# Two-layer decoder on one core: a hand-written tail, context copies on ScalarE alone, turning of the identity in the first waits, and split semaphores for the first loads

## The chip, the cores and the metric

The kernel runs on one core of a Trainium2 chip, as one program. Its time is the device time of one execution in microseconds (us). TensorE's matmuls (PE) and their weight loads (PEld), VectorE (DVE), ScalarE (ACT), GpSimd (POOL) and SyncE (SP) each have a queue of instructions of their own, run it in order, and wait for one another by semaphores. Transfers (DMA) are issued from a queue and land on their own.

## The reference

The input x has 32 batches of 56 tokens and 128 channels; the context has 1500 rows of 128 channels for each batch. All arithmetic is in f32.

```
x = layernorm(x + self_attention(x, 16 heads))
x = layernorm(x + softmax(x @ ctx.T / sqrt(128) + mask * NEG) @ ctx)      # first cross-attention
x = layernorm(x + fp8(x) @ Wf.T + bias)                                   # FFN
q, k, v = (gelu(x @ W1 + b1) @ W2 + b2 for three sets of weights)
x = layernorm(x + layernorm(tril(q @ k.T / scale) @ v) * ln_w + ln_b)
q, k, v = x @ Wq + bq, ctx @ Wk + bk, ctx @ Wv + bv
x = layernorm(x + softmax(q @ k.T / sqrt(128)) @ v)                       # second cross-attention
two of eight experts by their logits x @ wg.T + bg, weights = softmax of the two
out = layernorm(x + sum over the two of weight * (silu(x @ Wgate.T) * (x @ Wup.T)) @ Wdown.T)
```

## The kernel before

A tile is two batches, 112 token rows set out on 128 partitions, so there are T = 16 tiles. "Turning" means a transpose, done by TensorE as a matmul against the identity (`ident`, in the constants `kc`).

**Self-attention.** `step_a(r, u)` runs the tiles as a pipeline (`pipeline`), one tick a tile: turn x (L630), copy it out of the accumulator (ScalarE, L961 and L963), project queries, keys and values (L592, L595, L597), scores (L636), maximum and difference (VectorE, L1161 and L1172), exponential, turning and values, projection (`proj_w`, L654). SyncE issues the loads ahead of it in this order: constants (`w_k`), `qkv_w`, `proj_w`, two columns of biases, two broadcast rows of biases. All but the constants signal the semaphore `w_a`; TensorE, VectorE, ScalarE and POOL each wait for all six of them before their first use of any.

**The tile loop.** `fused(s)` runs for s = 0 to T + 3 and works on five tiles at a time: t = s in the first cross-attention, c = s - 1 in FFN and the MLP attention, d = s - 2 in the second cross-attention up to its probabilities, x = s - 3 in its values, the residual and LN6, and e = s - 4 in routing. Its instructions for each engine stand in the order of the text of `fused`, so this text is the order of the work. In the last four steps (s = T to T + 3) fewer and fewer of the five are live, and `if live(...)` drops the rest.

- The context of a tile is turned in six blocks (`context`, L541), two batches by three thirds of 500 columns, into accumulator banks 3, 4 and 5 in turn. `copy_context` takes them into `ctxT`: ScalarE blocks 0, 2, 3 and 5 (through its helper `copy`, L920), VectorE blocks 1 and 4 (L1129), both from bank 4. Block 4 can only be turned when block 1 has been copied.
- Scores go by thirds into banks 0 to 2 (L547), the second cross-attention's maximum is one reduction over all three (L1331), followed by two small operations that add the bias (`largest`, L1358 and L1360), the exponential (ScalarE, L1055), the turning of the probabilities (L672), their copies, and the values (L684), which VectorE divides (L1341). TensorE turns that (L788), multiplies it by the value weights (L813), VectorE adds the residual (L1369), LN6 gives X (L1218), which is turned (L863) for the logits (L717, L1314).
- In the MLP attention x3 (LN3, L1218) is turned (L774), goes through the hidden layer (L780), Gelu (L1033, with its table load, and one back to the exponential's, L1036), the second layer (L802, L810), scores and their mask (L824, L1383), values (L835), LN4 and LN5, which gives x4; x4 is turned (L735) for the second cross-attention's keys (L750, L751). A layer norm is statistics on VectorE, the power -0.5 on POOL (L447), and the normal on VectorE.

**Routing.** Tiles are routed in groups, `CHOICES = [(0, 4), (4, 4), (8, 4), (12, 3), (15, 1)]` (first tile, width). For a group `choose` ranks the eight experts and picks two (L1254 to L1264), TensorE counts (L703 to L705), VectorE finds each row's slot (`read_number`, `difference`, `place_rows`: L1270 to L1283) and the weights (`weigh`, L1289 to L1293), and POOL scatters the rows to their slots in memory, two indirect DMAs a tile (`scatter`, L455). A table of blocks and experts follows on VectorE (L1448 to L1463), then 35 expert blocks (`step_e`, the first turn of rows at L882). The expert weights are turned in 24 groups of four (`moe`, L697), copied by ScalarE (L916).

## Time and profile before

| | |
|---|---|
| median of 3 runs | 642.21 us (641.95 to 643.75) |
| the profiled execution | 642.77 us; its span in the trace 640.8 us, so 1.97 us lie around it |
| TensorE's mean granted clock | 0.951 of full speed |
| busy: PE, PEld | 562.8 us (88%), 429.6 us (67%) |
| busy: DVE, ACT, POOL | 402.9 us (63%), 352.8 us (55%), 186.6 us (29%) |
| the chain that ended last | PE 69%, DVE 11%, DMA 6%, issue 6%, ACT 3%, POOL 3% |
| stages in the span | self-attention from 4.9, tile loop to about 449, last four steps and routing to 511.6, expert blocks and output to the end |

A row of the timeline gives the start, the duration, the engine, the line of the kernel, what is written and read, and in brackets how long the engine had been idle and which event ended that. A matmul's f32 operands make several instructions, so "x48" stands for 24 matmuls of the program. The weight load (PEld) runs beside the matmul before it. Ends of matmuls are modelled, so a busy PE may contain short holes.

### The profile page before, as it was taken

The numbers are of one execution on the slowest core, as the hardware profiler recorded it, in microseconds if no ns is written. First come the engines' busy times: TensorE is split into PE (matmuls) and PEld (weight loads), VectorE is DVE, ScalarE is ACT, GpSimd is POOL, SyncE is SP. The second block draws the span as 40 slices with busy tenths as digits, with TensorE's granted clock in tenths as the row PEclk, the third lists the DMA queues.
The fourth block names the chain that finished last, engine by engine and source line by source line (L and its number), as shares of the span: only waits on it lengthen the run. The fifth ranks groups of instructions, "written<-read, shape, count | busy, mean of one in ns | idle before, by whom it ended". The sixth has DMA issues, their size and how long they took to land.

```text
span 640.8 us, 15073 instructions
## 1 busy us (share of the span) xinstructions
PE 562.8 (88%) x5237; PEld 429.6 (67%) x5238; DVE 402.9 (63%) x1249; ACT 352.8 (55%) x709; POOL 186.6 (29%) x354
## 2 busy tenths in 40 slices
PE   4899889878999999999999999998777499999930
PEld 2666556665677667766776776676546399999930
DVE  3899975444676567876667875678535544554535
ACT  2566555457557656665666566556413655656603
POOL 3033221120222122133323232323231424344332
PEclk9899999889999999999999999999867889999985
DMA  4699952122235524642563365230414111111132
GB/s 101 170 291 295 219 146 49 49 49 49 63 84 145 122 68 103 145 105 60 145 153 90 65 153 149 72 89 9 115 43 141 42 35 47 45 49 45 45 124 82
DMA packets 30727, 64.93 MB, mean 101 GB/s; under 512 B 5556, under 2 KB 16572, under 8 KB 30668
## 3 DMA queue, kind: packets, MB, share of 16 engines
q1 hardware_dynamic: 28244, 59.61, 36.5%
q0 software_dynamic: 2144, 4.43, 2.6%
q8 instruction: 36, 0.59, 0.4%
q14 instruction: 23, 0.19, 0.1%
q10 hardware_dynamic: 280, 0.11, 0.1%
HBM read 50.36 MB, written 13.78 MB: 100 GB/s over the span
## 4 chain that ended last, share of the span: by engine, by line
PE 69%; DVE 11%; DMA 6%; issue 6%; ACT 3%; POOL 3%; SPq 1%; POOLq 0%; DVEq 0%; ACTq 0%
PE ps L684 12%; PE ps L547 12%; PE ps L889 10%; PE ps L672 7%; PE ps L541 5%; PE ps L896 5%; DMA t<-in_x 4%; PE ps L780 2%; PE ps L636 2%; PE ps L611 2%; PE ps L583 2%; PE ps L748 1%; POOL rstd L447 1%; PE ps L802 1%; PE ps L810 1%
## 5 line engine op out<-in xcount | busy, mean ns | idle before, releaser
L447 POOL TENSOR_TENSOR rstd<-vare,minus_half 128x1 f32<-128x1 f32 x80 | 44.2, 552 | 228.5 <-DVE vare L1213 227.6
L547 PE MATMUL ps<-ctxT,t 128*64 128x500 f32 x384 | 99.0, 608 | 2.6 <-DVE ctxT L1129 1.5
L684 PE MATMUL ps<-ring,PT 125*64 125x128 f32 x1536 | 94.2, 277 | 0.0
L684 PEld LDWEIGHTS ps<-ring,PT 125*64 125x64 f32 x1536 | 84.5, 138 | 2.8 <-issue 0.8
L889 PE MATMUL ps<-ctxT 128*128 128x128 f32 x560 | 70.7, 281 | 0.0
L889 PEld LDWEIGHTS ps<-ctxT 128*128 128x128 f32 x560 | 67.0, 196 | 0.5
L672 PEld LDWEIGHTS ps<-kc,P 128*125 128x125 f32 x384 | 49.6, 202 | 20.0 <-issue 16.1
L672 PE MATMUL ps<-kc,P 128*125 128x128 f32 x384 | 58.4, 300 | 3.6 <-ACT P L1024 2.3
L920 ACT ACTIVATE PT<-ps 125x512 f32<-125x512 f32 x64 | 37.9, 594 | 41.9 <-PE ps L672 41.9
L1087 ACT ACTIVATE ctxT<-ring 128x512 f32 x70 | 40.1, 621 | 35.0 <-PE ps L889 31.2
L1331 DVE TENSOR_REDUCE small<-ps 128x1 f32<-128x1500 f32 x16 | 27.5, 1720 | 41.7 <-PE ps L547 41.6
L541 PE MATMUL ps<-kc,ring 125*128 125x125 f32 x384 | 51.6, 276 | 0.7 <-DVE ctxT L1129 0.5
L1478 DVE TENSOR_TENSOR ctxT<-ctxT,ps 128x512 f32<-128x512 f32 x35 | 24.1, 688 | 38.1 <-PE ps L889 34.1
L541 PEld LDWEIGHTS ps<-kc,ring 125*128 125x128 f32 x384 | 42.0, 143 | 6.6 <-DVE ctxT L1129 4.1
L1135 DVE CUSTOM_DVE_ANT_0 P<-ps,P 128x1500 f32<-128x1500 f32 x16 | 27.5, 1720 | 29.3 <-PE ps L547 29.3
L920 ACT ACTIVATE ctxT<-ps 128x500 f32<-128x500 f32 x64 | 35.8, 587 | 18.1 <-PE ps L541 18.1
L920 ACT ACTIVATE t<-ps 128x128 f32<-128x128 f32 (+2 forms) x51 | 16.9, 332 | 47.5 <-PE ps L738 26.6
L510 POOL DMA_INDIRECT expert_out<-ctxT,place x35 | 34.4, 983 | 15.9 <-issue 14.5
L455 POOL DMA_INDIRECT routed<-sent,slot x32 | 32.0, 1000 | 20.8 <-issue 16.2
L896 PE MATMUL ps<-wdown,ctxT 128*128 x280 | 37.1, 275 | 0.7 <-DVE ctxT L1483 0.7
L547 PEld LDWEIGHTS ps<-ctxT,t 128*64 128x64 f32 x384 | 20.9, 137 | 24.0 <-DVE ctxT L1129 10.9
L896 PEld LDWEIGHTS ps<-wdown,ctxT 128*128 128x128 f32 x280 | 34.1, 192 | 0.9 <-issue 0.9
(237 smaller groups left out, 1080.6 us busy)
## 6 DMA issues: line engine op xcount, KB each, us to landing
ring<-in_ctx SPq DMA_DIRECT2D x16, 1344.0 KB
P<-mask_scaled SPq DMA_DIRECT2D x32, 375.0 KB, 5.6
routed<-zeros SPq DMA_DIRECT2D x4, 1950.0 KB, 15.2
ring<-in_ctx SPq DMA_DIRECT2D x16, 156.0 KB
ctxT<-routed SPq DMA_DIRECT2D x35, 65.0 KB, 1.8
wdown<-in_L_ffn_Wdown SPq DMA_DIRECT2D x4, 512.0 KB, 4.3
ring<-expert_out SPq DMA_DIRECT2D x3, 512.0 KB
t<-in_x SPq DMA_DIRECT2D x28, 28.0 KB
```

Source lines behind the costliest of these rows:

```text
L447: nc.gpsimd.tensor_tensor(rstd[:, v:v + 1], vare[:, v:v + 1], minus_half[:], ALU.pow).then_inc(LN[k]["rs"], 1)
L455: nc.gpsimd.indirect_dma_start(routed, bass.IndirectOffsetOnAxis(slot[:, k, t:t + 1], 0), sent[k][:, t, :], None).then_inc(RS["scattered"] ...
L510: nc.gpsimd.indirect_dma_start(expert_out, bass.IndirectOffsetOnAxis(place[:, n:n + 1], 0), yblk[:, n, :], None).then_inc(block_st[n], 16)
L541: m = nc.tensor.transpose(ps[:, 3 + n % 3, SP * c:SP * (c + 1)], ctx_in[t % RING][0:SP, SC * b + 4 * third + c, :], ident[0:SP, 0:SP])
L547: m = nc.tensor.matmul(ps[HALF * b:HALF * (b + 1), third, 0:4 * SP], q[:, HALF * b:HALF * (b + 1)], ctxT[:, (t + 2) % RINGT, b, 4 * SP * t ...
L672: m = nc.tensor.transpose(ps[0:SP, 3 + n, 128 * c:128 * (c + 1)], src[:, w:w + SP], ident)
L684: m = nc.tensor.matmul(acc[HALF * b:HALF * (b + 1), :], PT[0:SP, c, HALF * b:HALF * (b + 1)], ctx_in[t % RING][0:SP, SC * b + c, :], start ...
L889: m = nc.tensor.matmul(ps[:, 1 + w, 128 * c:128 * (c + 1)], wblk[:, u % 2, w, 128 * c:128 * (c + 1)], xblkT[:, u % 2, :], start=True, stop ...
L896: m = nc.tensor.matmul(ps[:, 4, 0:128], hiddenT[:, (u - 1) % 2, 128 * c:128 * (c + 1)], wdown[:, bass.ds(e, 1), c, :].rearrange("p e d -> ...
L920: nc.scalar.activation(dst, src, ACT.Identity, **more).then_inc(done, 1)
L1087: ins = nc.scalar.activation(wblk[:, (u - 1) % 2, n, :], w[:, bass.ds(e, 1), :, :].rearrange("p e c h -> p (e c h)"), ACT.Identity)
L1135: nc.vector.tensor_tensor_reduce(P[0][:].rearrange("p (n w) -> p n w", n=3), ps[:, 0:3, 0:4 * SP], P[0][:].rearrange("p (n w) -> p n w", n ...
```

## The change

1. **Context copies.** For t > 0 ScalarE copies all six blocks, in order; VectorE's two are gone from the loop. Tile 0 is as before.
2. **The tail.** `STEPS` is now range(0, T): the loop runs for s = 0 to T - 1, and the four steps s = T to T + 3 are written out for TensorE, ScalarE, VectorE and POOL as straight code, in another order. The second cross-attention of tiles 14 and 15 takes its maximum by third (`top`, into `tops`), with `largest` over the three; the hidden layer, scores and values of different tiles alternate; the Gelu table is loaded ahead of x3's turn and the exponential's table behind the two copies of the second layer. Two accumulators have a place of their own for the last tile or two (`P_OV_LAST`, `P_PV2_LAST`). Groups are now of 4, 4, 4, 2, 1 and 1 tiles; `choose` is cut into `rank_experts` and `pick`, and `difference` may come ahead of `read_number`. The groups of expert weights and the scatters are spread otherwise.
3. **Turning of the identity.** TensorE turns `ident` ten times behind the wait for the constants, and eight times in each of the first four ticks, into bank 4, which nobody reads.
4. **Semaphores.** `qkv_w` signals `w_q`, the two bias columns, now issued ahead of `proj_w`, signal `w_b`, `proj_w` and the two rows `w_a`. TensorE waits for `w_q` at the first projection and for `w_a` at the first use of `proj_w`; ScalarE and VectorE wait for `w_b`, POOL for `w_a`.

The core of the diff:

```diff
-        CHOICES = [(0, 4), (4, 4), (8, 4), (12, 3), (15, 1)]
+        CHOICES = [(0, 4), (4, 4), (8, 4), (12, 2), (14, 1), (15, 1)]
...
-        W_A, W_C, Z_ALL = 16 * 6, 16 * 26, 16 * (T // U + 2)
-        STEPS = range(0, T + 4)
+        W_A, W_C, Z_ALL = 16 * 3, 16 * 26, 16 * (T // U + 2)
+        STEPS = range(0, T)
...
-                        pe.wait_ge(w_a, W_A)
+                        pe.wait_ge(w_q, 16)
...
+                if isinstance(r, int) and r == 0:
+                    keep_busy(8)
...
+            pe.wait_ge(w_k, 16)
+            keep_busy(10)
             pipeline(pe, step_a, 4, 2)
...
-                    copy_context(t, 0)
-                    copy_context(t, 2)
-                    copy_context(t, 3)
-                    copy_context(t, 5)
+                    for n in range(6):
+                        copy_context(t, n)
...
-                if live(t) and live(t + 1) and s >= 2:
-                    copy_context(t + 1, 1)
...
-                if live(t) and live(t + 1):
-                    copy_context(t + 1, 4)
```

New on TensorE, with what the tail calls, cut to its first half and its end:

```diff
+            def keep_busy(n):
+
+                for _ in range(n):
+                    nc.tensor.transpose(ps[:, 4, 0:128], ident, ident)
...
+            values_of(YS, T13, 0)
+            pe.wait_ge(CS["x3"], T15 + 1)
+            pe.wait_ge(YS["qT"], 2 * T14 + 2)
+            nc.tensor.transpose(P_X3T, X3, ident).then_inc(CS["xt"], 1)
+            values_of(YS, T13, 1)
+            pe.wait_ge(CS["xT"], T15 + 1)
+            for n in range(3):
+                m = nc.tensor.matmul(P_H[:, 128 * n:128 * (n + 1)], w1[:, n, :], X3T, start=True, stop=True)
+            m.then_inc(CS["h"], 1)
+            values_of(YS, T13, 2)
...
+            values_of(YS, T15, 0)
+            row_turned(T14)
+            values_of(YS, T15, 1)
+            logit(T14)
+            values_of(YS, T15, 2)
+            moe(EX)
...
+            counting(4)
+            for n in range(EX + 1, EX + 3):
+                moe(n)
+            row_turned(T15)
+            for n in range(EX + 3, EX + 5):
+                moe(n)
+            logit(T15)
+            for n in range(EX + 5, EX + 8):
+                moe(n)
+            counting(5)
```

New on VectorE, the maximum by third, and the middle of its tail:

```diff
+            def top(t, third):
+                if third == 2:
+                    dve.wait_ge(YS["s"], t + 1)
+                else:
+                    dve.wait_ge(YS["third"], 2 * (t - T14) + third + 1)
+                nc.vector.tensor_reduce(tops[:, t - T14, third:third + 1], ps[:, third, 0:4 * SP], AX.X, ALU.max).then_inc(YS["top"], 1)
...
+            logit(T13)
+            choose(3)
+            for third in range(3):
+                top(T15, third)
+            largest(T15)
+            difference(3)
+            outer(T14)
+            read_number(3)
+            place_rows(3)
+            residual(T14)
...
+            logit(T14)
+            rank_experts(4)
+            outer(T15)
+            pick(4)
+            residual(T15)
```

**ScalarE, one step of the loop**, from the copy of the row for the logits (its second row the copy of that X) to the copy of the turned rows. Before:

```order
L920 ACTIVATE t_1<-ps 128x128
L920 ACTIVATE sent<-sent 128x128
L920 ACTIVATE ctxT<-ps 128x500 x4
L920 ACTIVATE t_0<-ps 128x384
L988 ACTIVATE odds<-logit_gap 128x4
```

Now:

```order
L1055 ACTIVATE t_1<-ps 128x128
L1055 ACTIVATE sent<-sent 128x128
L1055 ACTIVATE ctxT<-ps 128x500 x6
L1055 ACTIVATE t_0<-ps 128x384
L1123 ACTIVATE odds<-logit_gap 128x4
```

Six context blocks stand in a row where four stood; what is around them is unchanged.

**TensorE, the start of the tail**, from the turns of the FFN's and the second cross-attention's inputs: the FFN, the key side, the values of tile 13 (`ring,PT`), scores (`ctxT,t_1`), the turn of x3 (`kc,x`) and the hidden layer (`x,w`). Before:

```order
L735 MATMUL ps<-kc,sent 128x128
L748 MATMUL ps<-wf,t_0 128x128
L750 MATMUL ps<-t_0,xwl 128x128
L751 MATMUL ps<-cols,t_0 128x1
L684 MATMUL ps<-ring,PT 64x128 x24
L547 MATMUL ps<-ctxT,t_1 64x500 x2
L774 MATMUL ps<-kc,x 128x128
L547 MATMUL ps<-ctxT,t_1 64x500 x2
L780 MATMUL ps<-x,w 128x128 x3
L788 MATMUL ps<-kc,t_1 128x128
L547 MATMUL ps<-ctxT,t_1 64x500 x2
```

Now:

```order
L916 MATMUL ps<-kc,sent 128x128
L919 MATMUL ps<-wf,t_0 128x128
L902 MATMUL ps<-t_0,xwl 128x128
L903 MATMUL ps<-cols,t_0 128x1
L721 MATMUL ps<-ring,PT 64x128 x8
L924 MATMUL ps<-kc,x 128x128
L721 MATMUL ps<-ring,PT 64x128 x8
L928 MATMUL ps<-x,w 128x128 x3
L721 MATMUL ps<-ring,PT 64x128 x8
L907 MATMUL ps<-ctxT,t_1 64x500 x2
L936 MATMUL ps<-t_0,w 128x128 x2
L938 MATMUL ps<-w,t_0 128x128
```

The turn of x3 stood behind all 24 matmuls of values and a third of scores; it stands behind 8 of the values now, and the hidden layer behind 16.

**POOL, the end of routing**, the rows around its scatters (`routed<-sent,slot`, two a tile) and the powers of the layer norms. Before:

```order
L447 TENSOR_TENSOR rstd<-vare,minus_half 128x1
L492 TENSOR_TENSOR t_1<-sent,rows 128x128
L455 DMA routed<-sent,slot 15872x130 x4
L447 TENSOR_TENSOR rstd<-vare,minus_half 128x1
L455 DMA routed<-sent,slot 15872x130 x2
L447 TENSOR_TENSOR rstd<-vare,minus_half 128x1
L455 DMA routed<-sent,slot 15872x130 x8
```

Now:

```order
L452 TENSOR_TENSOR rstd<-vare,minus_half 128x1 x2
L516 TENSOR_TENSOR t_1<-sent,rows 128x128
L460 DMA routed<-sent,slot 15872x130 x6
L452 TENSOR_TENSOR rstd<-vare,minus_half 128x1
L460 DMA routed<-sent,slot 15872x130 x2
L452 TENSOR_TENSOR rstd<-vare,minus_half 128x1
L460 DMA routed<-sent,slot 15872x130 x6
```

Of the eight scatters behind the last layer norm six are left, and two of these wait for the last group's weights, as before; the six of tiles 9 to 11 stand together.

## Rows read from the trace of the kernel before

**Rows 1.** Busy time by stretches: span, each engine's us (instructions), PEclk, DMA share, GB/s

```profile
160.00:440.00 280.00, 279.25 (x2608) 197.71 (x2608) 195.94 (x631) 172.97 (x347) 80.08 (x145) 1.00 0.43 104
440.00:520.00 80.00, 56.75 (x447) 44.90 (x447) 40.19 (x156) 32.75 (x71) 24.89 (x35) 0.81 0.25 70
```

**Rows 2.** Timeline of the start: start, us, engine, line, operation [idle before <-releaser]

```profile
3.62 0.35 POOL L417 COPY sent<-kc 128x16 f32<-128x16 f32 x2 [1.60 <-DMA kc<-shape_constants]
...
4.92 0.45 PE L630 MATMUL ps<-kc,t 128*128 128x128 f32 x1 [4.92 <-DMA t<-in_x]
...
5.65 0.35 ACT L963 ACTIVATE PT<-ps 128x224 f32<-128x224 f32 x1
...
7.35 0.77 PE L592 MATMUL ps<-t,qkv_w 128*128 128x128 f32 x2 [1.98 <-DMA rows<-in_L_attn_proj_b]
```

**Rows 3.** Waits, 160 to 440: engine, line waited for: us in total, times, longest

```profile
PEld ps L541 <- DVE ctxT L1129: 3.5, 13, 0.5
```

**Rows 4.** Timeline, context copies: the first two steps, and one from 336.7

```profile
123.61 0.64 PE L547 MATMUL ps<-ctxT,t 128*64 128x500 f32 x2 [0.26 <-DVE ctxT L1129]
...
143.82 1.06 PE L547 MATMUL ps<-ctxT,t 128*64 128x500 f32 x4 [1.22 <-DVE ctxT L1129]
...
336.68 0.59 ACT L920 ACTIVATE ctxT<-ps 128x500 f32<-128x500 f32 x1
...
337.26 0.67 DVE L1129 COPY ctxT<-ps 128x500 f32<-128x500 f32 x1
...
337.55 1.07 ACT L920 ACTIVATE ctxT<-ps 128x500 f32<-128x500 f32 x2 [0.28 <-PE ps L541]
...
339.80 0.22 PEld L547 LDWEIGHTS ps<-ctxT,t 128*64 128x64 f32 x4 [0.62 <-DVE ctxT L1129]
```

**Rows 5.** Timeline of the tail, first part, to the last tile's x4

```profile
452.51 3.94 PE L684 MATMUL ps<-ring,PT 125*64 125x128 f32 x48
...
453.76 0.35 DVE L1218 TENSOR_SCALAR x<-res,mv,rstd 128x128 f32<-128x128 f32 x1 [0.77 <-POOL rstd L447]
...
457.23 0.33 PE L774 MATMUL ps<-kc,x 128*128 128x128 f32 x1
...
460.56 1.72 DVE L1331 TENSOR_REDUCE small<-ps 128x1 f32<-128x1500 f32 x1 [2.44 <-PE ps L547]
...
470.11 0.45 PE L735 MATMUL ps<-kc,sent 128*128 128x128 f32 x1 [1.70 <-DVE sent L1218]
```

**Rows 6.** Timeline of the tail, second part, to the last logit

```profile
476.68 1.72 DVE L1331 TENSOR_REDUCE small<-ps 128x1 f32<-128x1500 f32 x1 [6.64 <-PE ps L547]
...
479.36 0.35 DVE L1341 TENSOR_SCALAR t<-ps,small 128x128 f32<-128x128 f32 x1 [0.89 <-DVE small L1337]
...
486.29 2.84 PE L684 MATMUL ps<-ring,PT 125*64 125x128 f32 x48
...
490.40 0.35 DVE L1341 TENSOR_SCALAR t<-ps,small 128x128 f32<-128x128 f32 x1
...
491.97 3.42 PE L697 MATMUL ps<-kc,ring 128*128 128x128 f32 x16
...
494.01 0.35 DVE L1218 TENSOR_SCALAR sent<-res,mv,rstd 128x128 f32<-128x128 f32 x1 [0.21 <-POOL rstd L447]
...
497.01 0.16 DVE L1314 TENSOR_TENSOR route<-ps,bg 128x8 f32<-128x8 f32 x1
```

**Rows 7.** Busy time by stretches, the choice of experts for tiles 12 to 14

```profile
486.60:490.20 3.60, 2.53 (x48) 2.29 (x42) 3.12 (x12) 0.00 (x0) 0.00 (x0) 1.00 0.66 185
```

**Rows 8.** Timeline of the tail, third part, to the first expert block

```profile
502.69 0.16 DVE L1293 TENSOR_TENSOR sent<-sent,odds 128x1 f32<-128x1 f32 x1
...
506.79 0.95 POOL L455 DMA_INDIRECT routed<-sent,slot  x1 [0.30 <-issue]
...
506.83 0.17 DVE L1463 TENSOR_SCALAR block_expert<-P 1x35 int32<-1x35 f32 x1
...
511.58 0.45 PE L882 MATMUL ps<-kc,ctxT 128*128 128x128 f32 x1 [6.54 <-DMA ctxT<-routed]
```

More of the change, by code:

```diff
@@ L754, in fused @@
                         moe(n)
-                if s == T + 1:
-                    pe.wait_ge(YS["qT"], 2 * d + 2)
-                    pe.wait_ge(YS["p"], d)
-                    for third in range(3):
-                        scores(YS, q2T, d, third)
                 if live(x):
@@ L874, in step_e @@
+            for n in range(EX + 1, EX + 3):
[7 more added lines that the diff above has]
+            counting(5)
+            for n in range(EX + 8, 3 * EX):
+                moe(n)
             def step_e(r, u):
@@ new lines, in _ @@
+            act.wait_ge(TR["pe"], T + 2)
+            copy(tr[0].rearrange("p n c -> p (n c)")[:, 0:256], P_TR[:, 0:256], TR["act"])
+            exponential(2)
+            key_side(T14)
+            nc.scalar.activation(act_nudge[:], minus_half[:], ACT.Gelu)
+            act.wait_ge(CS["xt"], T15 + 1)
+            act.wait_ge(CS["h"], T15)
+            copy(X3T, P_X3T, CS["xT"])
+            act.wait_ge(CS["h"], T15 + 1)
+            act.wait_ge(CS["w2m"], T15)
+            for n, bias in enumerate((B1Q, B1K, B1V)):
+                ins = nc.scalar.activation(hid[:, n, :], P_H[:, 128 * n:128 * (n + 1)], ACT.Gelu, bias=cols[:, bias:bias + 1])
@@ L1079, in _ @@
+            row_turned(T14)
+            copy(sent[1][:, T14, 0:C], X[:, T14, :], RS["x2"])
+            outer(T15)
+            exponential(4)
+            for n in range(EX, EX + 3):
+                copy_moe(n)
+            row_turned(T15)
+            copy(sent[1][:, T15, 0:C], X[:, T15, :], RS["x2"])
+            for n in range(EX + 3, EX + 8):
+                copy_moe(n)
+            exponential(5)
+            for n in range(EX + 8, 3 * EX):
+                copy_moe(n)
             act.wait_ge(RS["table"], 1)
```

326 lines of the change are left out of this document (259 added, 67 removed).

## The prediction, made before the changed kernel was run

> **What bounds the kernel now.** The busy time by stretches comes first. In the tile loop TensorE is busy for 279.25 of 280 us at the granted clock 1.00 [rows 1]: what doesn't come off TensorE's own stream is worth nothing there, and any wait inside that stream is. From 440 to 520 it is busy for 56.75 of 80 us at a mean clock of 0.81 [rows 1]; no engine is full there, so the chain of dependent steps is what counts. The two levels being 1.2 and 2.4 GHz, a mean of 0.81 is 0.38 of the stretch at the lower one, some 30 us. The timeline of the start shows what the first matmuls wait for [rows 2], the table of waits with one step's timeline the wait for the context copies [rows 3, 4], the timeline of the tail the order of its links [rows 5 to 8]. All durations are of the profiled execution, 642.77 us.
>
> **A, the start: -0.2.** The first projection starts at 7.35, released by a row of biases that it doesn't read; its input x was copied by 6.00 (5.65 + 0.35) [rows 2]. With a semaphore of its own for the first weights 1.35 us of wait go. What takes their place is the added turning of the identity: ten turns from about 3.6, when the constants are there [rows 2]. Sixteen turns took 3.42 us in a stretch at the lower clock [rows 6], 0.21 each, so the ten end at about 5.7 and x's own turn, at 4.92 before [rows 2], comes 0.8 later; eight more, 1.7 us, stand ahead of the projection, which so starts at about 7.7, 0.3 later than before. If TensorE's clock has risen by then, the matmuls behind it get back about 0.5. Hence -0.2. From below: the whole wait goes, -1.35. From above: one tick's eight turns at the lower clock uncovered, +1.7. In the three later ticks the turns lie beside VectorE's maximum and difference, so I cost them at nothing; without that cover each tick would pay 1.0 at the higher clock (the last sixteen-turn rate halved). ScalarE and VectorE now wait for two bias columns alone, issued ahead of the projection's second weights; POOL still waits for the rows, and nothing on the path waits for POOL there.
>
> **B, the context copies: -3.9.** Two of six blocks of each tile move from VectorE to ScalarE. VectorE's copy of block 1 runs from 337.26 to 337.93, and TensorE's turning of block 4 into that bank waits for it, 3.5 us in 13 waits, 0.27 each [rows 3, 4]. ScalarE starts block 0 at 336.68, and a pair takes 1.07 where one takes 0.59, so the pitch is 0.48 [rows 4]; block 1 would end at 336.68 + 0.48 + 0.59 = 337.75, 0.18 earlier. 13 x 0.18 = 2.4. In the first two steps, where the copy stood elsewhere in VectorE's order, TensorE waits 0.26 and 1.22 for it [rows 4]: 1.5 together. From above -1.5: the 13 waits are of the weight load's queue, and TensorE reads busy throughout [rows 1], so they may be hidden already. From below -5.0: all of both. I take 3.9, since a modelled busy time doesn't show a short hole and the load's wait does. The end of the six copies is the other check: block 4 is read by the scores at 339.80, behind VectorE's copy [rows 4]; ScalarE's fifth would end at 336.68 + 4 x 0.48 + 0.59 = 339.19, or when its turn allows, and VectorE's 0.67 us twice a step are free.
>
> **C, the tail: -8.0**, in four pieces.
> *Up to the last x4 (470.11): -3.1.* The normalised x3 of tile 15 is there at 454.11, but its turn comes at 457.23, behind 48 matmuls of values from 452.51 and a third of scores [rows 5]. Now it stands behind a third of the values, 452.51 + 3.94/3 = 453.83, so it goes at about 454.3: -2.9. The second third of values then stands ahead of the hidden layer, +0.4. The maximum over 1500 scores, 1.72 us at 460.56 [rows 5], no longer stands in one piece ahead of the masked product: -0.6 of it. Bounds -4.4 and -1.8: without the last two gains and with the values at the higher clock, or with all of 1.72 won.
> *From there to the last logit (497.01): -3.3.* The maximum starts at 476.68, when all three thirds of scores are there, and lasts 1.72 [rows 6]; by thirds only the last, about 0.7 by its share, follows: -1.0. Its bias then waits for tile 13's values at 479.36 + 0.35 although the maximum ended at 478.40 [rows 6]: -1.2. Tile 14's values end at 486.29 + 2.84 = 489.13, but VectorE takes them at 490.40 [rows 6], behind the choice of experts, twelve operations in 3.60 us [rows 7]: -1.05. The last row X is written at 494.36, while TensorE turns weights from 491.97 to 495.39 and ScalarE copies them, and its logit is added at 497.01 [rows 6]; the rewritten order puts the turns of weights around it: -1.0. Against that, the choice of two tiles now stands ahead of tile 15's maxima: 3.2 by the share of [rows 7], of which about 0.9 lies beside the scores, +2.3; and five operations of ranking, about 0.9 by the same row, ahead of tile 15's values. That leaves -1.05. The rest is the clock: TensorE worked about 21 of its 56.75 us at the lower clock (0.38 of them), which at the higher would be some 10 less; the new order fills its holes with other tiles' matmuls, and I take a fifth of that on the path, -2.2 (bounds 0 and -5).
> *The scatters: -1.6.* The last weights of the rows are ready at 502.85, but POOL issues eight scatters in a row, the last at 506.79, and the first expert block starts at 511.58 [rows 8], 4.8 after it. Now the six of tiles 9 to 11 and the two of 12 go earlier, those of 13 and 14 while tile 15 is still turned, and only two follow the weights: the last at about 504.4, its block at 509.2. But the table of blocks ends at 507.00 [rows 8], and its readers need their registers and one load more, about 2.9 by what lies between [rows 8]: 509.9. So 511.58 - 509.9 = 1.7, nearly all of it. What is late next is VectorE's table. Bounds -1.7 and 0.
> *The loads of the expert weights* keep their place; the second one's turning comes as late as before.
>
> Sum: -0.2 - 3.9 - 8.0 = -12.1 from 642.77, 630.7. The profiled execution stands 0.56 above the median, 642.21, so **630.1 us**.
>
> **Rivals.**
> *The lower clock stays.* For it: TensorE still has holes in a chain that passes through VectorE, POOL and ScalarE, and 30 us of this stretch were at the lower level, after holes [rows 1]. Against: a third of values, scores or a turn now stands in most of them. If none of the 2.2 comes back and the interleaved thirds on the path cost 1.1 more, C is -4.7 and the time 633.4; if all of the path's matmuls, some 10 us by my estimate (the 21 at the lower clock, halved), take double, C is +2 and the time 640.1, no gain that can be told. The Trainium skill ("TensorE: Matmul & The Clock Gate", section "Why this matters for your kernels") asks to avoid idle gaps between bursts of matmuls, as they bring the clock back down; by that rule this rival decides the tail. The trace agrees in kind, 1.00 in the full loop and 0.81 in the gapped stretch.
> *ScalarE becomes the wait in the loop*, the one that ends slower. Six copies in a row meet the scores only if the fifth is done by 339.7: 336.68 + 4p + 0.59 gives a pitch p of 0.60 at most. Each 0.1 more costs 0.4 a step, 6 us over 15 steps. At 0.8, which would need a longer copy or waits between them, the loop loses 12.3 and the time is 642.2 - 0.2 + 12.3 - 8.0 = 646.3; the slower side is reached from a pitch of about 0.76. Against it: 0.59 a copy, 0.48 in a pair [rows 4], and ScalarE is busy for 173 of 280 us [rows 1], so 13 x 1.2 us more fit. The Trainium skill ("TensorEngine Tiling (Array Packing)", section "PSUM Bottleneck") says to use ScalarE and VectorE both for emptying the accumulators; by that rule this part of the change is a loss. The rows rather say that ScalarE's copy is the shorter of the two here, 0.59 against 0.67 [rows 4].
> *Only the copies pay.* VectorE, whose list of the tail is as long as before, sets the end, and the reordering only trades one of its waits for another: C is -2, the time 636.1. For it: the choice ahead of the maxima costs 2.3, twice what any single gain behind it brings. Against: x3's turn and the scatters don't pass through it.
> *The split semaphores do nothing* (weights landing with the rows, turns in front): A at its bound of +1.7, 632.0, inside the range.
>
> **How the numbers follow.** Forecast 0.70; clock partly lost 0.13; only the copies 0.08; clock wholly lost 0.05; ScalarE 0.04. A measurement of this kernel can tell about 0.3%, 1.9 us, from no change, so faster is below 640.3 and slower above 644.1. Faster: 0.70 + 0.13 + 0.07 = 0.90, the last being most of the third case; same: 0.05 + 0.01 = 0.06; slower 0.04. The bounds of A, B and C together would give 625 at the lower end (-1.35 - 5.0 - 11); at the upper end the clock partly lost and only the copies lie at 633.4 and 636.1, so 637 leaves out the last two cases and a little of the others, under 2 in 10.
>
> **What would show it.** In the profile after: the first projection near 7.7 and not near 6; no wait for a copied context block among the waits of the loop, and steps 0.2 shorter; x3's turn behind one third of the values; VectorE's maxima in thirds, with the exponential 1 us behind the last scores; two scatters behind the last weights, and the first expert block about 2.9 behind the table. It is wrong if the loop's steps stay at their length or grow (B), if the mean clock of the tail is still about 0.8 and its chain is TensorE's (C, the first rival), or if VectorE is full from the last x4 to the table (the third).

## The result, and the profile after

The changed kernel takes 632.36 us (median of 4 runs, 630.88 to 634.44) beside 642.83 (641.95 to 643.75) for the kernel before: a ratio of 0.984, interval 0.980 to 0.987. Measured a second time, beside the kernel before again, it took 626.98 (6 runs, 625.21 to 631.02), ratio 0.978, interval 0.975 to 0.982. The median of all ten runs is 630.7. The profiled execution of the first measurement took 633.16, with a span of 631.3 in its trace.

I cut each span at the same four events: the FFN's matmul of step 0, that of tile 15, the last logit on VectorE, the first turn of an expert block. Microseconds, one execution each:

| kernel | to first FFN | to last FFN | to last logit | to first block | to the end | span |
|---|---|---|---|---|---|---|
| before | 125.96 | 325.21 | 45.84 | 14.57 | 129.22 | 640.8 |
| after | 126.94 | 321.70 | 40.07 | 12.21 | 130.38 | 631.3 |
| after, second trace | 121.35 | 322.53 | 38.90 | 11.99 | 129.33 | 624.1 |
| copies alone (e1) | 122.49 | 322.74 | 45.98 | 14.13 | 129.56 | 634.9 |
| tail alone (e3) | 123.93 | 325.37 | 38.90 | 12.01 | 129.59 | 629.8 |
| after, zero fills later (e5) | 118.93 | 322.52 | 38.82 | 11.98 | 129.35 | 621.6 |

Between before and after that is +1.0 up to the tile loop, -3.5 in it, -8.1 from the last FFN to the first expert block, +1.2 in the blocks. The same program took 5.6 more up to its first FFN in one execution than in another, and 1.2 more from its last FFN to its last logit, so neither column may be read from one trace.

**The start.** Timeline of after, start, duration, engine, line and operation, idle before and its releaser in brackets:

```profile
3.71 2.37 PE L603 MATMUL ps<-kc 128*128 128x128 f32 x10 [3.71 <-DMA kc<-shape_constants]
...
5.87 0.42 PE L661 MATMUL ps<-kc,t 128*128 128x128 f32 x1
...
6.08 1.52 PE L603 MATMUL ps<-kc 128*128 128x128 f32 x8
...
7.44 0.39 PE L623 MATMUL ps<-t,qkv_w 128*128 128x128 f32 x2
...
7.89 0.60 PE L628 MATMUL ps<-qkv_w,PT 128*112 128x128 f32 x4
...
11.61 1.07 DVE L1354 TENSOR_REDUCE t<-ps 128x16 f32<-128x896 f32 x1
```

The projection starts at 7.44 and now takes 0.39, against 7.35 and 0.77 [rows 2]: the clock is at 2.4 GHz by then. VectorE's first maximum comes at 11.61, in the kernel before at 13.15. But the sixteenth came at 95.81 (before 94.31). In between lie waits for the tiles' x:

```profile
81.20 0.30 PE L661 MATMUL ps<-kc,t 128*128 128x128 f32 x1 [3.46 <-DMA t<-in_x]
...
89.18 0.30 PE L661 MATMUL ps<-kc,t 128*128 128x128 f32 x1 [1.70 <-DMA t<-in_x]
```

The kernel before had three such waits, of 1.00, 2.40 and 2.20. The busy time from 40 to 100 (the last three figures are the granted clock, the DMA engines' busy share and GB/s), of before and then of after:

```profile
40.00:100.00 60.00, 52.89 (x650) 37.54 (x648) 52.87 (x141) 35.31 (x77) 15.86 (x38) 1.00 0.86 219
```

```profile
40.00:100.00 60.00, 51.81 (x608) 37.12 (x609) 50.95 (x138) 33.24 (x73) 15.98 (x38) 0.97 0.90 216
```

All 16 DMA engines are nearly full there, with the context and four fills of zeros, 1950 KB each, into the memory of the routed rows. A tile's x, 28 KB, has to share them.

**The loop and the tail.** Busy time of after by stretches, beside [rows 1]:

```profile
160.00:440.00 280.00, 279.04 (x2635) 199.30 (x2633) 187.39 (x610) 184.06 (x375) 79.80 (x146) 1.00 0.43 104
...
460.00:470.00 10.00, 6.58 (x35) 5.00 (x33) 6.25 (x23) 4.17 (x11) 6.30 (x10) 0.83 0.67 190
470.00:480.00 10.00, 8.55 (x102) 6.87 (x100) 7.75 (x32) 3.51 (x8) 3.06 (x4) 1.00 0.51 143
...
440.00:520.00 80.00, 63.00 (x508) 52.71 (x508) 46.38 (x186) 37.40 (x81) 29.38 (x42) 0.87 0.28 77
```

TensorE is as full in the loop as before; a wait there never showed in its busy time, only in the weight load's. The mean clock from 440 to 520 rose from 0.81 to 0.87; cut at the last FFN and the last logit, it rose from 0.77 to 0.85. What the weight load waits for in the loop (engine, line waited for: us in total, times, longest), where [rows 3] had 3.5 for VectorE's copy; before, and then after:

```profile
PEld ps L547 <- DVE ctxT L1129: 7.7, 13, 0.6
```

```profile
PEld ps L573 <- ACT ctxT L1055: 3.6, 13, 0.3
```

Turning a block no longer waits for a copy; these two rows are those of the scores, whose waits for a copy went from 7.7 to 3.6 us. The six copies of a step in the timeline:

```profile
334.82 2.98 ACT L1055 ACTIVATE ctxT<-ps 128x500 f32<-128x500 f32 x6
```

With 0.59 for the last [rows 4] the pitch is (2.98 - 0.59) / 5 = 0.48. The steady step went from 21.69 to 21.55 us.

The tail, up to the last tile's x4 (what was [rows 5]); L721 are tile 13's values by third:

```profile
449.99 1.97 PE L721 MATMUL ps<-ring,PT 125*64 125x128 f32 x16
...
451.89 0.48 PE L924 MATMUL ps<-kc,x 128*128 128x128 f32 x1
...
452.30 1.98 PE L721 MATMUL ps<-ring,PT 125*64 125x128 f32 x16
...
454.20 0.94 PE L928 MATMUL ps<-x,w 128*128 128x128 f32 x6
455.07 0.85 PEld L721 LDWEIGHTS ps<-ring,PT 125*64 125x64 f32 x16
455.07 1.09 PE L721 MATMUL ps<-ring,PT 125*64 125x128 f32 x16
...
464.35 1.15 PE L709 MATMUL ps<-kc,P 128*125 128x128 f32 x4 [3.06 <-ACT P L1221]
...
465.29 0.42 PE L960 MATMUL ps<-kc,sent 128*128 128x128 f32 x1
```

x3's turn (L924) stands behind one third. But the thirds on either side of it run at the lower clock, 1.97 and 1.98 where the last takes 1.09; in the second trace of after only the first does (1.97, 1.12 and 1.09). The second part, to the first expert block ([rows 6] and [rows 8]):

```profile
468.46 2.73 PE L907 MATMUL ps<-ctxT,t 128*64 128x500 f32 x12
...
471.82 1.85 DVE L1643 TENSOR_REDUCE tops<-ps 128x1 f32<-128x500 f32 x3
...
474.39 1.51 ACT L1221 ACTIVATE P<-ps,small 128x1500 f32<-128x1500 f32 x1 [5.29 <-DVE small L1653]
...
482.58 0.35 DVE L1626 TENSOR_SCALAR t<-ps,small 128x128 f32<-128x128 f32 x1
...
488.71 0.17 DVE L1617 TENSOR_TENSOR route<-ps,bg 128x8 f32<-128x8 f32 x1 [1.05 <-PE ps L899]
...
495.99 0.97 POOL L460 DMA_INDIRECT routed<-sent,slot  x1 [0.30 <-issue]
...
497.82 0.17 DVE L1752 TENSOR_SCALAR block_expert<-P 1x35 int32<-1x35 f32 x1
...
500.92 0.45 PE L1017 MATMUL ps<-kc,ctxT 128*128 128x128 f32 x1 [4.63 <-DMA ctxT<-routed]
```

All three maxima of tile 15 start at 471.82, after its last scores (468.46 + 2.73 = 471.19): the choice of experts stands ahead of them on VectorE. The last scatter is issued ahead of the table's end, and the first block follows the table by 3.10, where it took 4.75 [rows 8].

### The profile page after: what moved, and what is told of

Read it like the earlier page. It is cut to its first block and busy times, and to the rows that moved or that the text cites. A ratio compares the mean times of both kernels' runs of the same rounds, so it can differ in the third digit from the quotient of the medians.

```text
span 631.3 us, 15180 instructions
## 1 busy us (share of the span) xinstructions
PE 561.1 (89%) x5285; PEld 433.1 (69%) x5286; DVE 394.4 (62%) x1244; ACT 364.4 (58%) x740; POOL 186.7 (30%) x354
## 5 line engine op out<-in xcount | busy, mean ns | idle before, releaser
L721 PE MATMUL ps<-ring,PT 125*64 125x128 f32 x1536 | 97.0, 281 | 0.0
L573 PE MATMUL ps<-ctxT,t 128*64 128x500 f32 x360 | 91.3, 600 | 0.5 <-ACT t L1103 0.4
L721 PEld LDWEIGHTS ps<-ring,PT 125*64 125x64 f32 x1536 | 86.0, 140 | 3.4 <-issue 1.0
L709 PEld LDWEIGHTS ps<-kc,P 128*125 128x125 f32 x384 | 46.8, 191 | 22.1 <-issue 15.9
L709 PE MATMUL ps<-kc,P 128*125 128x128 f32 x384 | 55.8, 289 | 5.6 <-ACT P L1221 3.3
L1055 ACT ACTIVATE ctxT<-ps 128x500 f32<-128x500 f32 x94 | 47.0, 610 | 7.9 <-PE ps L567 7.9
L567 PE MATMUL ps<-kc,ring 125*128 125x125 f32 x384 | 49.7, 278 | 0.6 <-DMA ring<-in_ctx 0.6
L1530 DVE TENSOR_REDUCE small<-ps 128x1 f32<-128x1500 f32 x14 | 24.1, 1720 | 32.5 <-PE ps L573 32.4
L573 PEld LDWEIGHTS ps<-ctxT,t 128*64 128x64 f32 x360 | 19.9, 135 | 18.3 <-issue 11.3
```

The lines of the kernel that those rows point to most:

```text
L567: m = nc.tensor.transpose(ps[:, 3 + n % 3, SP * c:SP * (c + 1)], ctx_in[t % RING][0:SP, SC * b + 4 * third + c, :], ident[0:SP, 0:SP])
L573: m = nc.tensor.matmul(ps[HALF * b:HALF * (b + 1), third, 0:4 * SP], q[:, HALF * b:HALF * (b + 1)], ctxT[:, (t + 2) % RINGT, b, 4 * SP * t ...
L709: m = nc.tensor.transpose(ps[0:SP, 3 + n, 128 * c:128 * (c + 1)], src[:, w:w + SP], ident)
L721: m = nc.tensor.matmul(acc[HALF * b:HALF * (b + 1), :], PT[0:SP, c, HALF * b:HALF * (b + 1)], ctx_in[t % RING][0:SP, SC * b + c, :], start ...
L1055: nc.scalar.activation(dst, src, ACT.Identity, **more).then_inc(done, 1)
```

## The experiments

Each was timed beside the kernel before on the same chip; "tail" is the time from the last FFN to the last logit.

**Each part alone.** e1_copies is the kernel before with the copies on ScalarE and nothing else:

```diff
-                    copy_context(t, 0)
-                    copy_context(t, 2)
-                    copy_context(t, 3)
-                    copy_context(t, 5)
+                    for n in range(6):
+                        copy_context(t, n)
```

> The kernel before with only the context copies moved to ScalarE. My theory: 4.0 us faster than before, as the tile loop of the changed kernel gained 4.0 us between the first step and the tail (offsets +1.5 and -2.5 us); each steady step 0.14 shorter, the first two steps together 1.5 or more shorter. Rival 1, the 13 steady waits were hidden already: 1.5 us faster, steady steps at 21.69 us as before. Rival 2, ScalarE becomes the wait: slower than before, with waits for ScalarE's copies of over 0.5 us a step.

Measured 637.73 (6 runs), ratio 0.993 (0.991 to 0.995). The loop took 322.74 against 325.21: -1.07 in its first two steps, and 12 steady steps at 0.14, some -1.4 by subtraction. So the 4.0 that I expected came in the whole time (-4.4 by the ratio), but not in the loop, where I expected it; one trace does not settle where the rest lies. The pitch of the copies holds, so ScalarE does not become the wait.

e2_start is the kernel before with the semaphores and the turns:

```diff
-                        pe.wait_ge(w_a, W_A)
+                        pe.wait_ge(w_q, 16)
...
+            pe.wait_ge(w_k, 16)
+            keep_busy(10)
```

> The kernel before with only the start changed (split semaphores and the turning of the identity). My theory: the stage ends on x loads that land behind saturated DMA engines, so VectorE's second maximum comes 1.5 us earlier, the tenth 1.0 earlier, and the last one within 0.5 of before or later; the whole time is the same within 1 us. Rival, the start's gain goes through: 1.0 to 1.5 us faster, with the last maximum still 1.0 earlier. Second rival, the start itself makes the loads later: 1.5 us slower.

Measured 640.25 (12 runs), ratio 0.9964 (0.9947 to 0.9982), so -2.3 us, between -1.2 and -3.4. Its loop (325.34) and tail (45.90) are those of before. Its sixteenth maximum came at 93.37, and x was waited for too (1.39 at 86.73). My theory, that the loads take the start's gain back, is not borne out: the gain went through, as the first rival has it, if anything by more. VectorE's first maximum comes at 11.6 to 12.8 in all ten traces with the split semaphores and at 13.2 to 13.9 in the four without.

e3_tail is the changed kernel with the start and the copies of before:

```diff
-                    for n in range(6):
-                        copy_context(t, n)
+                    copy_context(t, 0)
+                    copy_context(t, 2)
+                    copy_context(t, 3)
+                    copy_context(t, 5)
...
-                        pe.wait_ge(w_q, 16)
+                        pe.wait_ge(w_a, W_A)
```

> The changed kernel with the start and the context copies as before, so only the tail is new. My theory: 7.0 us faster than before, as the trace of the changed kernel gives (start of the tail to the end, offsets -2.5 and -9.5), of which about 8.1 up to the first expert block and 1.1 given back in the blocks. Rival, the tail is worth all that its first expert block gained: 8.1 us faster, nothing given back. Second rival, it lives on what the loop left it: under 5 us.

Measured 632.58 (4 runs), ratio 0.986 (0.984 to 0.988), some -9.1 us. From the last FFN to the first block it took 50.91, before 60.41. The tail gains without the other two parts, and more than the 7.0 expected; in its trace 0.4 is given back in the blocks, not 1.1. By the ratios the parts alone sum to -4.4 - 2.3 - 9.1 = -15.8; the change as a whole gave -10.3 in its first measurement and -14.0 in its second, whose interval (-16.1 to -11.9) holds the sum.

**What the turns do.** e4_no_turns is the changed kernel without them:

```diff
-                if isinstance(r, int) and r == 0:
-                    keep_busy(8)
...
-            pe.wait_ge(w_k, 16)
-            keep_busy(10)
```

> The changed kernel without the turning of the identity, split semaphores kept. My theory: the same as the changed kernel within 1 us, since the stage ends on loads, though the first projection starts at 6.0 to 6.2 and its matmuls take twice as long as with the turns. Rival, the turns' higher clock is what pays: 1.0 to 1.5 us slower than the changed kernel. Second rival, the turns cost: 1 us faster than it.

Measured 628.2 (6 runs), ratio 0.977 (0.974 to 0.980): the changed kernel's second ratio again. Timeline of its start:

```profile
5.94 0.80 PE L623 MATMUL ps<-t,qkv_w 128*128 128x128 f32 x2 [0.68 <-ACT PT L1094]
...
11.77 1.09 DVE L1350 TENSOR_REDUCE t<-ps 128x16 f32<-128x896 f32 x1 [0.60 <-PE ps L667]
```

Without the turns the projection starts 1.5 earlier and takes twice as long, and the first maximum is 0.16 later. The turns shift the wait for the clock; they buy nothing that can be told. By elimination the start's gain is that of the semaphores; they were not timed alone.

after_again is the changed kernel, unedited, measured with the next three.

> The changed kernel once more, beside the next three. My theory, that the self-attention stage ends on loads and varies by some 4 us from run to run, gives a time anywhere from 628 to 634 us, with the tail (last FFN input to the last logit) at 40 to 40.5 us and the steady steps at 21.55 us as before; only the time of the first step's FFN moves, between 122 and 127 us. Rival, the turning of the identity makes the loads later: that FFN stays at 126.5 or later and the time at 631 or more, against the 628.2 of the kernel without the turns.

It came out below what I expected: the median is 626.98 (625.21 to 631.02), and the tail of its trace took 38.90 and not 40 to 40.5. Its trace has self-attention 5.6 shorter than the first one, and one wait for x on TensorE (0.96).

The tail takes one of two courses, and the two traces of after show both without an edit. In the traces of after, e4, e6 and e10 the loop's step 0 (from its FFN to the next) took 18.3, and tile 14's exponential starts 14.1 to 14.8 behind the last FFN; in the second trace of after and in e5, e9, e11 and e12 step 0 took 19.7, and that exponential starts 13.0 to 13.2 behind it. The lower clock lies on other matmuls in the one than in the other. What decides between them is not shown. A difference of 1.2 between the tails of two versions, one trace each, is therefore no gain or loss by itself.

**The loads behind the zero fills.** e5_zeros_late is the changed kernel with the four zero fills issued in steps 1 to 4 of the loop, not in ticks 8 to 11 of self-attention:

```diff
-                elif n < 2 * (T // U):
-                    z = n - T // U
-                    nc.sync.dma_start(routed[...], zeros[...]).then_inc(RS["zero"], 16)
-                else:
+                elif n >= 2 * (T // U):
...
+                z = i - 1
+                if 0 <= z < T // U:
+                    nc.sync.dma_start(routed[...], zeros[...]).then_inc(RS["zero"], 16)
```

> The changed kernel with the four fills of the routing buffer with zeros (8 MB of writes) issued in the steps 1 to 4 of the tile loop instead of in the ticks 8 to 11 of the self-attention. My theory, the x loads wait behind these writes: ticks 10 to 16 keep their 5.2 us, the last maximum comes at 88 to 89 instead of 93 to 96, and the time is 5 us less than the changed kernel's. Rival 1, the context loads alone fill the engines: last maximum at 92 or later, same time within 1.5 us. Rival 2, the fills come back in the loop as waits for contexts or masks: last maximum earlier, but the first steps longer by as much.

Measured 623.9 (5 runs, 622.97 to 624.86), ratio 0.972 (0.969 to 0.975): 3.1 below the second measurement of the changed kernel. I expected 5. Its slowest run lies below the fastest of those six (625.21). Its busy time:

```profile
40.00:100.00 60.00, 57.26 (x710) 41.48 (x708) 54.48 (x151) 37.74 (x84) 17.15 (x40) 1.00 0.52 126
```

The DMA share falls from 0.90 to 0.52, TensorE waits for no x, the sixteenth maximum comes at 89.42, and the ticks keep their length of about 5.2. In all six traces with the fills moved (e5, e6, e8, e10, e11 and e12) the first FFN comes at 117.7 to 121.0, in all eight others at 121.4 to 126.9; the loop is no longer for it.

e8_before_zeros_late makes the same move in the kernel before.

> The kernel before with the same move of the fills. My theory: 5 us faster than before, last maximum at 89 to 90, which shows that the wall of loads was there before the change. Rival 1, contexts fill the engines: same within 1.5 us. Rival 2, waits in the loop take it back: same, with longer first steps.

Measured 639.63 (9 runs), ratio 0.9953 (0.9931 to 0.9974), -2.6 of 642.23, again half of what was expected. Its DMA share is 0.53, its sixteenth maximum at 90.92. So the fills held up the kernel before as well. If they took back what the start gains, moving them should be worth more in the changed kernel: 3.1 beside 2.6 is too close to tell.

**The order on VectorE in the tail.** e9_max_first is the changed kernel with tile 15's maxima ahead of the choice of experts, and tile 15's division (`outer`) ahead of tile 14's logit:

```diff
-            choose(3)
             for third in range(3):
                 top(T15, third)
             largest(T15)
+            choose(3)
...
+            outer(T15)
             logit(T14)
             rank_experts(4)
-            outer(T15)
```

> The changed kernel with VectorE's three maxima and their bias for tile 15 ahead of the choice of experts for tiles 12 and 13, and tile 15's division ahead of tile 14's logit. My theory, the choice in front costs what I had put at 2.3 us: tile 15's exponential starts 1.8 us earlier behind the last scores, and the last logit comes 1.0 to 1.8 earlier, the same from there on; the time is 1 to 2 us less than the changed kernel's. Rival, another wait takes its place (the counting behind the choice, or tile 14's row): exponential earlier, last logit within 0.3 of the changed kernel's.

Measured 633.53 (6 runs), ratio 0.986 (0.983 to 0.988): slower than the second measurement's 626.98. Its timeline:

```profile
464.18 3.41 PE L907 MATMUL ps<-ctxT,t 128*64 128x500 f32 x12
...
467.64 0.68 DVE L1643 TENSOR_REDUCE tops<-ps 128x1 f32<-128x500 f32 x1 [0.16 <-PE ps L907]
469.05 1.51 ACT L1221 ACTIVATE P<-ps,small 128x1500 f32<-128x1500 f32 x1 [4.19 <-DVE small L1653]
...
471.99 0.40 PE L740 MATMUL ps<-route,kc 128*128 128x16 f32 x2 [1.77 <-DVE route L1460]
473.47 0.84 PE L709 MATMUL ps<-kc,P 128*125 128x128 f32 x3
```

The exponential starts 1.46 behind the last scores (3.20 in after), as it should. But on TensorE the counting of the chosen experts (L740) stands ahead of the turning of tile 15's probabilities (L709), and now waits for the choice. The mean clock from 470 to 480 is 0.66, in after 1.00, and the tail takes 44.22. So I cut the choice in two and moved the counting as well, in e10_max_first, made from e5; tile 15's division again stands ahead of tile 14's logit and ranking, and ScalarE takes tile 14's turned row ahead of tile 15's exponential:

```diff
-            counting(3)
...
+            counting(3)
...
-            choose(3)
...
+            rank_experts(3)
...
+            pick(3)
...
+            outer(T15)
             logit(T14)
             rank_experts(4)
-            outer(T15)
```

> On the kernel with the late fills: tile 15's maxima ahead of the choice of experts for tiles 12 and 13, with that choice cut around tile 14's division, and the counting that follows it on TensorE behind tile 15's probabilities and a third of its values, so that it can't stand in front of them. My theory, in e9_max_first the counting's wait took the gain and the hole lowered the clock: here tile 15's exponential starts 1.4 us behind the last scores instead of 3.2, TensorE has no wait of 1.8 for the choice, and the last logit comes 1 to 2 us earlier than the 38.8 us behind the last FFN; 622 to 623 us. Rival, VectorE's list is what counts, whatever its order: last logit within 0.5 of 38.8. Second rival, the clock decides: a low clock between 470 and 480 and 3 us more, as in e9_max_first.

Measured 625.86 (6 runs), ratio 0.974 (0.972 to 0.977), tail 40.20 against 38.82 in e5. The exponential again starts 1.46 behind the scores (e5 2.53), and tile 15's values are divided 0.7 earlier. But all of it is lost at the next choice, that for tile 14, as the same view shows:

```profile
472.10 0.35 DVE L1626 TENSOR_SCALAR t<-ps,small 128x128 f32<-128x128 f32 x1 [1.04 <-issue]
...
474.93 0.17 DVE L1460 TENSOR_TENSOR route<-route 128x8 f32<-128x8 f32 x1
...
475.13 0.29 DVE L1631 TENSOR_TENSOR res<-ps,t 128x128 f32<-128x128 f32 x1
...
475.15 0.39 PE L740 MATMUL ps<-route,kc 128*128 128x8 f32 x2 [1.33 <-DVE route L1460]
```

Tile 15's residual (L1631) stands behind that whole choice on VectorE now, 3.03 behind the start of its division (L1626), in e5 1.68. TensorE's counting (L740) waits for the same choice. The exponential to the end of the values takes 8.48, in e5 7.48, and the row X to the last logit 2.81, in e5 2.06, at the lower clock. The tail of after, which took the same course, is 40.07, so the edit made no difference that can be told there. The whole time can't be told from e5's. My theory that another order on VectorE is worth a microsecond here has fallen for the two orders tried: the choice held up TensorE's counting in the one and VectorE's own residual in the other.

e6_whole_max, from e5, takes one maximum over 1500 scores for tiles 14 and 15:

```diff
-                nc.vector.tensor_reduce(tops[:, t - T14, third:third + 1], ps[:, third, 0:4 * SP], AX.X, ALU.max).then_inc(YS["top"], 1)
+                nc.vector.tensor_reduce(small2[:, v, 0:1], ps[:, 0:3, 0:4 * SP], AX.XY, ALU.max).then_inc(YS["nb"], 1)
```

> On the kernel with the late fills (623.9 us): the maxima of tiles 14 and 15 in one reduction each behind the last third of scores, as before the change. My theory: 1.0 us slower than it, since tile 14's exponential starts 1.05 later (1.72 against 0.67) and tile 15's no later (its three maxima stand behind the choice of experts anyway, 1.85 against 1.72). Rival, the prediction's own term for tile 15 holds: 2 us slower. Second rival, the maximum is not on the path: within 0.3.

Measured 626.58 (6 runs), ratio 0.977 (0.974 to 0.980), tail 40.71, 1.9 longer than e5's. But 1.08 of that lies ahead of any maximum: from the last FFN to the second third of tile 14's scores it took 9.30 against 8.22, at a lower clock, and in after, whose maxima are by third, it took 9.16. Tile 14's exponential is 0.58 later behind its scores, tile 15's no later: 2.37 and 2.53 behind the last scores, since the three short maxima have no scores to lie beside. So the thirds are worth about 0.6 at tile 14's exponential in this trace. What that is worth at the end is not shown: e6 and e5 took different courses, and the intervals of their ratios touch.

**The clock in the tail.** e11_tail_turns, from e5, turns the identity 12 times in the wait for tile 14's exponential and 20 times ahead of the expert blocks:

```diff
+            keep_busy(12)
...
+            for _ in range(20):
+                nc.tensor.transpose(ps[:, 2, 0:128], ident, ident)
```

> On the kernel with the late fills: twelve turns of the identity in TensorE's 3 us wait for tile 14's exponential, and twenty behind the last expert weight, in its wait of 4.6 us for the first block. My theory, the lower clock after these two waits costs 1 us and 2 us: the stretch from the first block to the second shrinks from 4.0 by 1 to 1.5, the tail by up to 1; 621 to 622 us. Rival, the turns run at the lower clock themselves and only stand in the way: same or up to 1 us slower, granted clock behind them still under 0.85.

Measured 625.05 (6 runs), ratio 0.974 (0.971 to 0.978), tail 37.70. The timeline of e5, and then of e11, at the first matmuls behind that wait, and the scores of tile 15:

```profile
456.22 1.22 PE L709 MATMUL ps<-kc,P 128*125 128x128 f32 x4 [3.05 <-ACT P L1221]
...
460.63 3.40 PE L907 MATMUL ps<-ctxT,t 128*64 128x500 f32 x12
```

```profile
451.80 1.47 PE L603 MATMUL ps<-kc 128*128 128x128 f32 x12
...
455.02 0.70 PE L709 MATMUL ps<-kc,P 128*125 128x128 f32 x4 [1.75 <-ACT P L1224]
...
458.27 2.73 PE L907 MATMUL ps<-ctxT,t 128*64 128x500 f32 x12
```

Behind the 12 turns the clock holds (1.00 from 450 to 470, in e5 0.76 and then 0.90), and the tail is 1.1 shorter, one trace each of the same course. The 20 stood in the way: the first block comes 3.81 behind the table, not 3.10, and the gain expected in the blocks did not come (130.2 from the first one to the end, in e5 129.4). Whole times of e5 and e11 can't be told apart.

e12_two_gaps keeps the 12, drops the 20, and puts 14 turns ahead of the inputs of the last FFN:

```diff
+            for _ in range(14):
+                nc.tensor.transpose(ps[:, 1, 0:128], ident, ident)
...
+            keep_busy(12)
```

> On the kernel with the late fills: the twelve turns ahead of tile 14's exponential kept, the twenty in front of the expert blocks left out, and fourteen more in the 2.5 us wait ahead of the last FFN's inputs. In e11_tail_turns the first twelve brought the clock from 0.90 to 1.00 between 460 and 470 and the tail from 38.8 to 37.7 us, and the last twenty set the first block back from 3.1 to 3.8 us behind the table. My theory: from tile 12's logit matmul to the last logit 43.2 us become 41.6 (1.1 of the second wait, 0.5 of the first), the first block 3.1 behind the table again; 622 to 622.5 us, which would beat both kernels by the most. Rival, the turns in the first wait run into it or the clock falls in another place: 42.5 or more, 623 or more.

Measured 624.64 (6 runs), ratio 0.974 (0.971 to 0.976). Its timeline at the first gap:

```profile
438.55 1.72 PE L913 MATMUL ps<-kc 128*128 128x128 f32 x14
...
442.67 0.46 PE L921 MATMUL ps<-wf,t 128*128 128x128 f32 x2 [0.76 <-DVE route L1620]
443.67 1.97 PE L721 MATMUL ps<-ring,PT 125*64 125x128 f32 x16
```

The FFN runs in 0.46 (e5 0.77), and then the first third of the values runs at the lower clock all the same, 1.97 as in e5, and the second in 1.31, in e5 1.09. From tile 12's logit to the last one it took 42.61, in e5 43.17, in e11 42.06: the second set of turns gained nothing, the clock fell at another place.

## Why it came out so, by the prediction's steps

That the total came within 2.3 of 632.36 is in part luck. Timed alone, the parts give -2.3, -4.4 and -9.1 where I had -0.2, -3.9 and -8.0, in sum 3.7 more than forecast; the whole change gave less than their sum in its first measurement and about as much in its second.

**A, the start (-0.2).** The projection's start was met (7.44, forecast 7.7). The term that failed is what comes back behind it: the first maximum is 1.5 earlier where I took 0.5, and e4 has nearly the same maximum without any turn, so the turns' cost and gain meet there. Over many runs the start is worth -2.3 in e2 (interval -3.4 to -1.2), at or beyond my lower bound of -1.35; what it gains beyond that maximum is open. What I never priced is the stretch from 40 to 100: there TensorE waits for x, behind zero fills and context, and the kernel before showed these waits. e5 and e8 show by moving the fills that they cost some 3 us with either start. That they take the start's gain back is not shown. In the profiled execution of after, self-attention even ended 1.0 later, with the highest DMA share of all, 0.90; but three executions with the start of before (before, e1, e3) lie between 122.5 and 126.0, so a single one tells nothing here.

**B, the copies (-3.9).** The mechanism held: VectorE's copy is gone from the waits. The size was off: the steady step gained 0.14, not 0.18, and the first two gained 1.07 in e1 where I took 1.5, so -2.5 in e1's loop. The loop of after took 3.5 less, but 1.4 of its step 0 is a matter of the clock there: the turns of its probabilities (x12) took 2.92 in before, 1.73 in after and 2.69 in the second trace of after, so the same program had it either way. The row that misled me is probably the weight load's wait: 0.27 each was not all on TensorE's path, and a wait of the scores for a copy stays, 0.28 each. By the whole time e1 gave -4.4, near the forecast, but this is not in its loop.

**C, the tail (-8.0).** The sum was met, -8.13 in this trace and -9.5 in the second, by pieces that partly weren't. Two of my names there were one tile too low (the division at 479.36 is of tile 14, the values at 486.29 are tile 15's); the places and durations hold. Links of the chain in us, "measured" being after less before:

| link | before | after | measured | after, second trace | forecast |
|---|---|---|---|---|---|
| last FFN to x3's turn | 6.06 | 3.25 | -2.8 | 3.24 | -2.9 |
| to x4's turn | 12.88 | 13.40 | +0.5 | 12.61 | -0.2 |
| to tile 15's scores done | 6.52 | 5.90 | -0.6 | 6.88 | clock: -2.2, with two links below |
| to its exponential | 3.85 | 3.20 | -0.65 | 2.45 | +0.1 |
| to its values done | 8.65 | 7.48 | -1.2 | 7.48 | clock |
| to their division | 1.27 | 0.71 | -0.6 | 0.70 | -0.15 |
| to X | 3.61 | 3.47 | -0.1 | 3.47 | clock |
| to the last logit | 3.00 | 2.66 | -0.3 | 2.06 | -1.0 |
| to the table | 9.82 | 9.11 | -0.7 | 8.89 | 0 |
| to the first block | 4.75 | 3.10 | -1.65 | 3.10 | -1.6 |

x3's turn and the scatters came as worked out, and the table is what is late next, with the block 3.10 behind it; the 2.9 that I had there is an estimate that rows 8 do not show. The hidden layer did not: the third of values in front of it takes 1.98 at the lower clock and 1.12 in the second trace, where I had costed 0.4 for it. The choice ahead of the maxima was costed at +2.3 as if it were a plain loss; in the two other orders tried, e9 and e10, it held up something else. The sign that I gave, an exponential 1 us behind the last scores, left that choice out: it is 3.20, and 2.45 in the second trace. Not foreseen at all: between logit and table, `difference` runs in VectorE's wait for the counting (L1476 to L1478 ahead of L1470), -0.7. The clock's -2.2 was an estimate; the three links that I put it on sum to -1.9 (-1.0 in the second trace), though the order of the scores is in them too. Of the 8.1, 1.2 was given back in the expert blocks of this execution, where two turns of rows waited 0.53 and 0.43 for their DMA; in the second trace of after it is 0.1.

**The rivals.** The lower clock gave way from x4's turn to the last logit, where the mean granted clock rose from 0.78 to 0.87 (0.89 in the second trace); from the last FFN to x4's turn it stayed, 0.77 before and 0.81 after. The rule on gaps in "TensorE: Matmul & The Clock Gate" of the Trainium skill, section "Why this matters for your kernels", agrees in kind with e11, where filling a gap with 12 turns brings the next matmuls from 1.22 to 0.70; e12, and after beside e4, show filled gaps that bring nothing to the end. ScalarE as the wait is refuted by the pitch of 0.48. The Trainium skill's advice in "TensorEngine Tiling (Array Packing)", section "PSUM Bottleneck", to empty the accumulators with both engines is not borne out here, and the measurement decides: six copies on one engine take 2.98, and the step is 0.14 shorter. That only the copies pay is refuted by e3. That the start does nothing is refuted by e2; that this is the semaphores' doing is inferred from e4, where the turns are left out.

**Open.** What sets the length of a single execution: the changed kernel's lay between 625.2 and 634.4. What decides between the two courses of the tail. Where the part of e1's ratio lies that its loop doesn't show. Whether the turns pay once the fills are moved; e5 without turns was not tried.

## What to carry to other kernels

Before pricing a gain at a stage's start, look along the whole stage for a wait of another kind: here large fills, issued early, held up 28 KB loads, and moving them was worth as much as the whole change to the start and gave the lowest median of all (623.9). When an instruction is brought forward on one engine's queue, check which older instruction now waits in front, there and on the engine that reads it: the wait moved to TensorE's counting in e9 and to VectorE's residual in e10. A stage whose length differs by 5 us between executions of one program, or a tail that differs by 1.2, is judged by many runs, not by one trace.

## What the runs showed of the hardware

Loads of 28 KB waited up to 3.5 us on TensorE's path while the 16 DMA engines were busy for 0.83 to 0.90 of their time, and not at 0.52. Turning the identity in a wait kept the matmuls behind it at 2.4 GHz (0.70 in place of 1.22, and 0.46 in place of 0.77), but in e12 it fell a microsecond later all the same: the first third of the values took 1.97 as without the turns, where a third at the higher clock takes 1.09. Which matmuls of the tail run at the lower clock differed between two executions of one program (1.98 and 1.12 for the same third), and the tail by 1.2 us with it. ScalarE took six 128x500 blocks out of the accumulators in 2.98 us, 0.48 each once they follow one another.
